# Spreading the scan's keys and queries on ScalarE, and a projection whose centring moves to TensorE

## The chip, the cores and the metric

The kernel runs on one core of one Trainium2 chip. The metric is the device time of one execution in microseconds (us). Engines are named as the profile names them: PE (TensorE matmul), PEld (its weight loads), DVE (VectorE), ACT (ScalarE), POOL (GpSimd), SP (SyncE, which here only issues DMAs; SPq is its queue).

## The reference, cut to what matters

An image `x` of 256 channels by 112 x 112 goes through four layers: a window-attention gate with a group norm, a gated sum of max pools, a recurrent token mixer, and a 4x4 blur added to the image. The change lies in the third layer. Its scan, per head of 32 channels (`HD`) and per chunk of 16 tokens (`CS`):

```python
def step(carry, inp):
    W1c, b1c = carry
    xq, xk, xv, et = inp
    Z1 = xk @ W1c + b1c
    grad = _ln_l2_bwd(Z1, xv - xk, g, bb)
    Attn1 = jnp.tril(xq @ xk.swapaxes(-1, -2))
    b1_bar = b1c - jnp.tril(et) @ grad
    Z1_bar = xq @ W1c - et * Attn1 @ grad + b1_bar
    last_eta = et[..., -1, :, None]
    W1n = W1c - (last_eta * xk).swapaxes(-1, -2) @ grad
    b1n = b1c - (last_eta * grad).sum(-2, keepdims=True)
    return ((W1n, b1n), xq + _ln(Z1_bar, g, bb, EPS_IN))
```

`XQ` and `XK` are projections of the layer-normed tokens with a rotary embedding, `XV` a projection without one, `et` a learning rate from a sigmoid of a fourth projection. All 784 chunks are in sequence; 8 heads go side by side.

## The kernel before

Stages follow one another with a barrier between: gate and load, max pools, `project_tokens`, `scan`, `finish_tokens`, `filter_image`. Two of them change.

`project_tokens` makes, for each of 98 tiles of 128 tokens: queries (to `q_dram`), transposed keys and queries (`kqT_dram`), and scan rows of key, target and rate (`row_dram`). Every engine runs its own list of steps per turn; the helper `skewed` (L502) runs turn i with step s = i - lag and wraps two turns into a hardware loop, so that the waits count with registers. Buffers are double (p = s % 2). The steps of a tile, with line and lag:

- ACT `normalise` (lag 0, L743/L745): normed tokens `xf` and squares `sq`. PE `project` (lag 1, L788 to L793): the projection, the mean, the mean square.
- DVE `mean`, `minus_variance`, `variance` (lag 2, L840 to L849), POOL `deviation` (lag 2, L694: power -0.5), DVE `keys_queries` and `values_rates` (lag 2, L874, L879: PSUM to SBUF with scale and bias), POOL `rotate` (lag 3, L699 times cosine, L706 the sum) and DVE `first_halves`, `second_halves` (lag 2, L885, times sine).
- lag 4: PE `turn_over` (L801/L802, transposes), ACT `rate` (L734 sigmoid, L737 keys' rows) and `features` (L752), DVE `scaled_keys` (L854), `less_values` (L858), `target_sums` (L862), `centre` (L866): key times weight, less value, less its mean over the head.
- lag 5: POOL `target` (L711: times the rate). SP stores: `store_q` (L665, lag 4), `store_scan` (lag 5: features L670, rows L674).

`rotate` may not overwrite its buffer before the store of queries two tiles earlier has landed: `stored(pool, q_stored, p, h)`.

`scan` runs the 784 chunks as 98 tiles of 8, all unrolled. Chunk n's chain is PE L1182 into `z`, DVE L1306 to L1325 (with ACT's square root L1108), and PE again. PE also makes the next tile's products from `kqE`, the keys and queries spread into blocks by head: POOL `spread` (L1038, four operations of 128x256 a tile), from what a DMA loaded. POOL also makes `rates` (L1031) and `masked` (L1046) once and four times a tile. ACT has per chunk L1108, L1097, L1118, L1119, and in some chunks a copy (L1075, L1085, L1092).

## Time and profile before

| | us |
|---|---|
| median of 3 runs (lowest, highest) | 3086.82 (3080.41, 3088.03) |
| the profiled execution | 3085.58 |
| its span | 3083.8 |
| gate, load and max pools | 0 to 563 |
| projection: set up, loop | 563 to 612, 612 to 1115 |
| scan | 1134 to 2697 |
| finish and filter | to 3083.8 |

Over the span PE is busy 69%, DVE 86%, ACT 44%, POOL 36%. These are averages over stages with different limits; what a change is worth is read from its own stage. A row of a timeline gives start, duration, engine, line, operation, out<-in, and in brackets how long the engine stood idle before and what released it.

### The profile page before, as it was taken

What the parts mean: (1) busy time and instruction counts of PE and PEld (TensorE: products, weight loads), DVE (VectorE), ACT (ScalarE), POOL (GpSimd) and SP (SyncE); (2) the same over time, 40 slices, a digit from 0 to 9 for tenths busy, and PEclk for the clock granted to TensorE, in tenths of its full rate; (3) what the DMA queues carried; (4) which work ended last, traced back from release to release, by engine and by line L of the source; (5) the groups of instructions that cost most, each with busy time, mean ns of one, the idle gap of its engine ahead of it and who ended that gap; (6) DMA issues with size and microseconds to landing.
All of it is one profiled execution on the core that took longest, in us unless ns stands there. A gap on an engine that the chain in (4) does not pass through costs nothing. (4 is left out here: it accounts for less than half of the span.)

```text
span 3083.8 us, 125791 instructions
## 1 busy us (share of the span) xinstructions
PE 2121.3 (69%) x49112; PEld 1486.9 (48%) x49112; DVE 2655.1 (86%) x10562; ACT 1350.3 (44%) x4849; POOL 1103.9 (36%) x1329
## 2 busy tenths in 40 slices
PE   1000000277777759999999999999999999947889
PEld 1000000144444436666666666666666666623379
DVE  6999999789999978888888888888888888869966
ACT  5100200055555535555555555555555555435455
POOL 0000000078888853333333333333333333245400
PEclk9555555599999965555555555555555555567889
DMA  4000000123333322222222222222222222143212
GB/s 172 0 0 0 0 0 0 56 107 139 131 139 131 137 94 48 47 48 45 48 48 48 47 45 48 48 48 47 46 47 48 48 49 48 35 143 129 72 73 102
DMA packets 379986, 197.29 MB, mean 64 GB/s; under 512 B 260016, under 2 KB 349368, under 8 KB 378296
## 3 DMA queue, kind: packets, MB, share of 16 engines
q1 hardware_dynamic: 378216, 189.41, 21.6%
q8 instruction: 376, 6.16, 0.8%
q14 instruction: 162, 1.33, 0.1%
q10 hardware_dynamic: 1232, 0.39, 0.1%
HBM read 98.14 MB, written 91.52 MB: 62 GB/s over the span
## 5 line engine op out<-in xcount | busy, mean ns | idle before, releaser
L1046 POOL TENSOR_TENSOR scan_lhs<-scan_raw_sb,scan_pair_mask 128x128 f32<-128x128 f32 x392 | 172.8, 461 | 940.3 <-ACT scan_raw_sb L1085 940.3
L1108 ACT ACTIVATE scan_sc_root<-scan_st 128x1 f32<-128x1 f32 x784 | 159.0, 203 | 693.1 <-DVE scan_st L1308 693.1
L1038 POOL TENSOR_SCALAR scan_kq_blocks<-scan_kq_compact,constants 128x256 f32<-128x256 f32 x392 | 358.7, 929 | 9.3 <-DMA scan_kq_compact<-dram_kq_features 9.2
L1161 PE MATMUL scan_zbar_ps<-scan_grad_sum,constants 32*32 32x128 f32 x1568 | 358.4, 406 | 0.0
L764 PE MATMUL ps_qk<-constants,proj_w_nat 128*128 128x128 f32 x8 | 2.2, 434 | 500.1 <-DMA proj_b_row<-in_ttt_b_dram 500.1
L1182 PE MATMUL scan_z_ps<-scan_grad,scan_lhs_scaled 32*32 32x32 f32 x6264 | 257.6, 246 | 123.0 <-DVE scan_grad L1325 111.4
L1188 PE MATMUL scan_w_ps<-scan_grad,scan_lhs_scaled 32*64 32x32 f32 x6264 | 341.9, 299 | 0.0
L460 DVE SCALAR_TENSOR_TENSOR pool<-pool,limits 128x12768 f32<-128x12768 f32 (+2 forms) x24 | 322.1, 13422 | 2.4 <-POOL pool L398 1.6
L1118 ACT ACTIVATE scan_lhs_scaled<-scan_lhs,scan_sc_rq 128x128 f32<-128x128 f32 x784 | 315.0, 402 | 7.7 <-DVE scan_sc_rq L1313 0.6
L1306 DVE CUSTOM_DVE_ANT_0 scan_sc_y<-scan_z_ps,scan_g_lr 128x32 f32<-128x32 f32 x784 | 150.1, 191 | 149.5 <-PE scan_z_ps L1182 132.2
L1177 PEld LDWEIGHTS scan_zbar_ps<-scan_w_state,scan_kq_blocks 64*32 64x32 f32 x6272 | 154.8, 136 | 237.4 <-issue 224.7
L1188 PEld LDWEIGHTS scan_w_ps<-scan_grad,scan_lhs_scaled 32*64 32x64 f32 x6264 | 237.3, 199 | 50.0
L1177 PE MATMUL scan_zbar_ps<-scan_w_state,scan_kq_blocks 64*32 64x32 f32 x6272 | 260.2, 248 | 0.0
L1157 PE MATMUL scan_z_ps<-scan_grad_sum,constants 32*32 32x32 f32 x6272 | 258.6, 246 | 0.2 <-issue 0.2
L1182 PEld LDWEIGHTS scan_z_ps<-scan_grad,scan_lhs_scaled 32*32 32x32 f32 x6264 | 152.5, 134 | 207.8 <-DVE scan_grad L1325 188.4
L1170 PE MATMUL scan_z_ps<-scan_w_state,scan_kq_blocks 64*32 64x32 f32 x6272 | 246.7, 239 | 0.1
L1195 PE MATMUL scan_zbar_ps<-scan_grad,scan_lhs_scaled 32*32 32x32 f32 x6272 | 242.7, 236 | 0.3 <-DVE scan_grad L1325 0.3
L764 PEld LDWEIGHTS ps_qk<-constants,proj_w_nat 128*128 128x128 f32 x8 | 1.4, 216 | 500.2 <-DMA proj_b_row<-in_ttt_b_dram 500.2
L1325 DVE SCALAR_TENSOR_TENSOR scan_grad<-scan_sc_zc,scan_sc_e,scan_sc_m 128x32 f32<-128x32 f32 x784 | 213.5, 272 | 28.8 <-DVE scan_sc_e L1321 0.9
L1321 DVE CUSTOM_DVE_ANT_0 scan_sc_junk<-scan_z_ps,scan_sc_m,scan_sc_rq 128x32 f32<-128x32 f32 x784 | 196.8, 251 | 28.4
L1119 ACT ACTIVATE scan_sc_rate<-scan_last_rate,scan_sc_rq 128x1 f32<-128x1 f32 x784 | 219.0, 279 | 0.0
L1318 DVE SCALAR_TENSOR_TENSOR scan_sc_m<-scan_rows,scan_sc_root,scan_sc_yc 128x32 f32<-128x32 f32 x784 | 215.9, 275 | 2.0 <-ACT scan_sc_root L1108 1.4
(294 smaller groups left out, 5740.6 us busy)
## 6 DMA issues: line engine op xcount, KB each, us to landing
dram_scan_rows<-proj_row SPq DMA_DIRECT2D x98, 272.0 KB, 2.1
scan_rows<-dram_scan_rows SPq DMA_DIRECT2D x784, 34.0 KB, 2.1
dram_kq_features<-proj_kqT SPq DMA_DIRECT2D x98, 256.0 KB, 2.1
scan_kq_compact<-dram_kq_features SPq DMA_DIRECT2D x196, 128.0 KB, 2.5
image<-in_x_dram SPq DMA_DIRECT2D x8, 1568.0 KB, 20.1
dram_q_tokens<-proj_qk_rotated SPq DMA_DIRECT2D x98, 128.0 KB, 1.7
dram_scan_outputs<-scan_zbar SPq DMA_DIRECT2D x784, 16.0 KB, 1.6
fin_z<-dram_scan_outputs SPq DMA_DIRECT2D x14, 896.0 KB, 5.0
```

The costliest lines, as they stand in the source:

```text
L460: step(nc.vector.scalar_tensor_tensor(out=at(1 - b, 0, 0, r, c), in0=at(b, o, 0, r, c) if rows else at(b, 0, o, r, c), scalar=k.limits[:, ...
L1038: nc.gpsimd.tensor_scalar(kqE[:, p, :, :, j // 2, j % 2, :], kqc[:, j // 2, :, p * CH:(p + 1) * CH, :], k.chan_head[:, j % 2:j % 2 + 1], N ...
L1118: nc.scalar.activation(lhs_s[:, n % 2, :], lhs[:, p, n, :], ACT.Copy, scale=rq[:]).then_inc(lhs_ready, 1)
L1119: nc.scalar.activation(rate_s[:], last_rate[:], ACT.Copy, scale=rq[:]).then_inc(rate_ready, 1)
L1157: nc.tensor.matmul(out[rows_of(r)], k.pair_ones[rows_of(r)], gsum[rows_of(r), w % (2 * CH), :], start=True, stop=False)
L1161: last = nc.tensor.matmul(zb_ps[half][rows_of(r), 0:HALF * HD], k.pair_ones[rows_of(r)], gsum[rows_of(r), at:at + HALF, :].rearrange("p n ...
L1170: last = nc.tensor.matmul(out[rows_of(r)], kqE[half, p, r // 2, n, 0].rearrange("p h t -> p (h t)"), wsb[half, w, r // 2, :], start=False, ...
L1177: nc.tensor.matmul(zbar(n)[rows_of(r)], kqE[half, p, r // 2, n, 1].rearrange("p h t -> p (h t)"), wsb[half, w, r // 2, :], start=False, st ...
L1182: last = nc.tensor.matmul(out[rows_of(r)], pairs[rows_of(r)], grads[rows_of(r)], start=False, stop=True)
L1188: last = nc.tensor.matmul(w_ps[half, r // 2 * 512:r // 2 * 512 + HD], lhs_s[rows_of(r), n % 2, 2 * PW:], grad[rows_of(r), n % 2, :], start ...
L1195: last = nc.tensor.matmul(zbar(n)[rows_of(r)], lhs_s[rows_of(r), n % 2, PW:2 * PW], grad[rows_of(r), n % 2, :], start=(n % HALF == 0), sto ...
L1318: nc.vector.scalar_tensor_tensor(out=m[:], in0=u, scalar=root[:], in1=yc[:], op0=ALU.mult, op1=ALU.add).then_inc(m_ready, 1)
```

## The change

The projection: the loop is unrolled (`in_step`), so waits are on constants. The centring over each head is folded into the weights of the values and into a small matrix `centred`, by which PE multiplies the transposed keys (`centred_keys`); DVE then subtracts the values straight from PSUM. Four DVE steps on the keys become one, and the variance takes two instructions, its square sum read from PSUM. `rotate` is split: `cosines` stands last in POOL's turn, with lag 2. ACT copies rows, then features, then normalises. Value and row buffers become triple. SP's order is rows, queries, features. A further 1 KB load (`gcol`) and ten more set-up instructions on DVE are added.

The scan: POOL's `spread` goes to ACT, in chunks 1 to 3 of each tile (one, two and one operation).

```diff
-                skewed(sp, [(4, store_q), (5, store_scan)], TILES)
+                in_step([(5, store_rows), (4, store_q), (4, store_features)], TILES)
...
-                skewed(pool, [(5, target), (2, deviation), (3, rotate)], TILES)
+                in_step([(2, deviation), (3, rotate), (5, target), (2, cosines)], TILES)
...
-                skewed(act, [(4, rate), (0, normalise), (4, features)], TILES)
+                in_step([(4, rate), (4, features), (0, normalise)], TILES)
...
+                def centred_keys(s, p, h):
+
+                    pe.wait_ge(kqT_ready, s + 1)
+                    reused(pe, uc_ready, s)
+                    for g in range(2):
+                        last = nc.tensor.matmul(pu[p][:, g * P:(g + 1) * P], kqT[:, p, g * P:(g + 1) * P], centred[:, g, :],
+                                                start=True, stop=True)
+                    last.then_inc(gk_done, 1)
+
+                in_step([(4, turn_over), (1, project), (4, centred_keys)], TILES)
...
+                def less_values(s, p, h):
+                    dve.wait_ge(gk_done, s + 1)
+                    reused(dve, row_ready, s)
+                    nc.vector.tensor_tensor(u1[:, p, :], pu[p][:, 0:C], vt[:, s % 3, 0:C], ALU.subtract).then_inc(uc_ready, 1)
...
+                in_step([(5, less_values), (2, keys_queries), (2, values_rates), (2, first_halves), (2, second_halves),
+                         (1, mean), (1, variance)], TILES)
...
-                            pool.wait_ge(w_updated, T * CH + 2)
-                        spread(T + 1, 1 - p)
+                            pool.wait_ge(grad_ready, T * CH)
...
+                def spread(T, p, j):
+
+                    act.wait_ge(kq_loaded[p], kq_in(T))
+                    nc.scalar.activation(kqE[:, p, :, :, j // 2, j % 2, :], kqc[:, j // 2, :, p * CH:(p + 1) * CH, :], ACT.Copy,
+                                         scale=k.chan_head[:, j % 2:j % 2 + 1]).then_inc(kqE_ready, 1)
...
+                        if n in (1, 2, 3) and T < TILES - 1:
+                            if n == 1:
+                                act.wait_ge(w_updated, T * CH + 2)
+                            for j in ((0,), (1, 2), (3,))[n - 1]:
+                                spread(T + 1, 1 - p, j)
```

POOL's queue in the projection, one turn of the loop before (in brackets the semaphores waited on; `q_stored1` is the landed store of queries):

```order
L711 TENSOR_TENSOR proj_row<-proj_u,proj_row 128x8x32 [waits lr_ready,uc_ready]
L694 TENSOR_TENSOR proj_st<-proj_st,proj_minus_half 128x1 [waits var_ready]
L699 ISA [waits pqk_ready]
L699 TENSOR_TENSOR proj_rope_a<-proj_qk,proj_rope 128x512
L543 ISA [waits ropeB_ready,ropeA_ready]
L706 TENSOR_TENSOR proj_qk_rotated<-proj_rope_a,proj_rope_b 128x512 [waits k_copied,gk_ready,kqT_done,q_stored0]
```

and a turn and a half of the same queue after:

```order
L680 TENSOR_TENSOR proj_rstd<-proj_st,proj_minus_half 128x1 [waits var_ready]
L693 TENSOR_TENSOR proj_qk_rotated<-proj_rope_a,proj_rope_b 128x512 [waits kqT_done,q_stored0,k_copied,ropeB_ready,ropeA_ready]
L698 TENSOR_TENSOR proj_row<-proj_u,proj_row 128x8x32 [waits lr_ready,uc_ready]
L685 TENSOR_TENSOR proj_rope_a<-proj_qk,proj_rope 128x512 [waits pqk_ready]
L680 TENSOR_TENSOR proj_rstd<-proj_st,proj_minus_half 128x1 [waits var_ready]
L693 TENSOR_TENSOR proj_qk_rotated<-proj_rope_a,proj_rope_b 128x512 [waits kqT_done,q_stored1,k_copied,ropeB_ready,ropeA_ready]
```

The sum (now L693) stands ahead of the target (L698), and between a target and the next sum lie the cosines (L685) and the power (L680).

SP's queue from the projection's first store on, before (stores of queries, features, rows; `x2` are the queries of tiles 0 and 1):

```order
L665 DMA dram_q_tokens<-proj_qk_rotated 128x256 [waits rope_ready] x2
L670 DMA dram_kq_features<-proj_kqT 128x512 [waits kqT_ready]
L674 DMA dram_scan_rows<-proj_row 128x544 [waits row_ready,k_copied]
L665 DMA dram_q_tokens<-proj_qk_rotated 128x256 [waits rope_ready]
L670 DMA dram_kq_features<-proj_kqT 128x512 [waits kqT_ready]
```

and after:

```order
L647 DMA dram_q_tokens<-proj_qk_rotated 128x256 [waits rope_ready]
L652 DMA dram_kq_features<-proj_kqT 128x512 [waits kqT_ready]
L658 DMA dram_scan_rows<-proj_row 128x544 [waits row_ready,k_copied]
L647 DMA dram_q_tokens<-proj_qk_rotated 128x256 [waits rope_ready]
L652 DMA dram_kq_features<-proj_kqT 128x512 [waits kqT_ready]
```

Before, the queries of tile s+2 follow the rows of tile s; now the queries of tile s+1 do, and the rows wait for the target that POOL makes in the same turn.

ACT's queue in the scan after, from chunk 1 of a tile into chunk 2 (square root, copy of the state, scaled left sides, rate, then the spreads):

```order
L1064 ACTIVATE scan_kq_blocks<-scan_kq_compact,constants 128x16x16 [waits kq_loaded1,w_updated]
L1099 ACTIVATE scan_sc_root<-scan_st 128x1 [waits scan_stat]
L1086 COPY scan_w_state<-scan_w_ps 128x64 [waits w_updated]
L1109 ACTIVATE scan_lhs_scaled<-scan_lhs,scan_sc_rq 128x128 [waits scan_zbar_added,scan_rq]
L1110 ACTIVATE scan_sc_rate<-scan_last_rate,scan_sc_rq 128x1
L1064 ACTIVATE scan_kq_blocks<-scan_kq_compact,constants 128x16x16 [waits kq_loaded1] x2
```

The rows L1064 are new on ACT and stand ahead of the next chunk's square root; before, the other four rows of a chunk follow one another here.

## Rows read from the trace of the kernel before

**Rows 1.** Busy time by stage: projection loop, then scan; columns in the first line

```profile
core 0: us, PE busy (x) PEld busy (x) DVE busy (x) ACT busy (x) POOL busy (x), PEclk, DMA share, GB/s
612.00:1115.00 503.00, 360.28 (x1568) 240.92 (x1568) 454.44 (x1079) 258.29 (x682) 393.12 (x392) 0.98 0.35 130
1134.00:2697.00 1563.00, 1438.34 (x45748) 1014.52 (x45736) 1325.37 (x8621) 814.87 (x3767) 584.81 (x876) 0.50 0.22 46
```

**Rows 2.** Timeline of one turn of the projection: POOL, two DVE operations, one store

```profile
899.30 1.27 POOL L699 TENSOR_TENSOR proj_rope_a<-proj_qk,proj_rope 128x512 f32<-128x512 f32 x1
900.04 0.82 DVE L858 TENSOR_TENSOR proj_u<-proj_u,proj_vt 128x256 f32<-128x256 f32 x1
900.89 1.42 POOL L706 TENSOR_TENSOR proj_qk_rotated<-proj_rope_a,proj_rope_b 128x512 f32<-128x512 f32 x1 [0.32 <-POOL proj_rope_a L699]
...
902.67 0.74 POOL L711 TENSOR_TENSOR proj_row<-proj_u,proj_row 128x256 f32<-128x256 f32 x1 [0.36 <-DVE proj_u L866]
...
903.55 0.43 DVE L854 TENSOR_TENSOR proj_u<-proj_qk_rotated,proj_g_row 128x256 f32<-128x256 f32 x1
903.63 0.33 SPq L674 DMA_DIRECT2D dram_scan_rows<-proj_row  x1
903.70 0.68 POOL L694 TENSOR_TENSOR proj_st<-proj_st,proj_minus_half 128x1 f32<-128x1 f32 x1 [0.28 <-DVE proj_st L849]
...
904.35 1.27 POOL L699 TENSOR_TENSOR proj_rope_a<-proj_qk,proj_rope 128x512 f32<-128x512 f32 x1
```

**Rows 3.** Groups by line, 700 to 1100 us: DVE steps that stay

```profile
L885 DVE TENSOR_TENSOR proj_rope_b<-proj_qk,proj_rope 128x256 f32<-128x256 f32 x160 | 65.9, 412 | 0.0
...
L874 DVE SCALAR_TENSOR_TENSOR proj_qk<-ps_qk,proj_st,proj_proj_bias 128x512 f32<-128x512 f32 x81 | 60.8, 751 | 22.3 <-POOL proj_st L694 18.0
...
L879 DVE SCALAR_TENSOR_TENSOR proj_vt<-ps_v,proj_st,proj_proj_bias 128x264 f32<-128x264 f32 x80 | 38.2, 478 | 0.0
...
L844 DVE SCALAR_TENSOR_TENSOR proj_st<-proj_st 128x1 f32<-128x1 f32 x80 | 31.9, 398 | 2.8
```

**Rows 4.** Timeline of PE in that turn: its first and last group

```profile
902.44 0.32 PE L801 MATMUL ps_t<-constants,proj_qk_rotated 128*128 128x128 f32 x1 [1.31 <-POOL proj_qk_rotated L706]
...
905.54 0.50 PE L793 MATMUL ps_v<-proj_wc,proj_sq 128*128 128x1 f32 x4
```

**Rows 5.** DMA issues: count, KB each, median us to landing

```profile
dram_scan_rows<-proj_row SPq DMA_DIRECT2D x98, 272.0 KB, 2.1
...
dram_q_tokens<-proj_qk_rotated SPq DMA_DIRECT2D x98, 128.0 KB, 1.7
```

**Rows 6.** Timeline of the projection's last turns: the sum on POOL

```profile
1110.84 1.32 POOL L706 TENSOR_TENSOR proj_qk_rotated<-proj_rope_a,proj_rope_b 128x512 f32<-128x512 f32 x1
```

**Rows 7.** Timeline of the projection's set-up: DVE

```profile
573.19 0.48 DVE L811 TENSOR_SCALAR proj_lnb<-constants,proj_ln_b 128x128 f32<-128x128 f32 x2 [10.18 <-DMA proj_b_row<-in_ttt_b_dram]
...
611.46 0.75 DVE L832 TENSOR_TENSOR proj_wc<-proj_wc,proj_g_row 128x256 f32<-128x256 f32 x2
```

**Rows 8.** All starts of L1306 (min/median/max ns, first and last start)

```profile
L1306 DVE CUSTOM_DVE_ANT_0 scan_sc_y<-scan_z_ps,scan_g_lr x784: 177/192/192, 1134.5 to 2696.0; 128x32 f32<-128x32 f32 x196
```

**Rows 9.** Timeline of one scan tile, DVE: first operation of chunks 1 to 6

```profile
2015.48 0.19 DVE L1306 CUSTOM_DVE_ANT_0 scan_sc_y<-scan_z_ps,scan_g_lr 128x32 f32<-128x32 f32 x1 [0.16 <-PE scan_z_ps L1182]
...
2017.60 0.19 DVE L1306 CUSTOM_DVE_ANT_0 scan_sc_y<-scan_z_ps,scan_g_lr 128x32 f32<-128x32 f32 x1
...
2019.71 0.19 DVE L1306 CUSTOM_DVE_ANT_0 scan_sc_y<-scan_z_ps,scan_g_lr 128x32 f32<-128x32 f32 x1 [0.16 <-PE scan_z_ps L1182]
...
2021.71 0.19 DVE L1306 CUSTOM_DVE_ANT_0 scan_sc_y<-scan_z_ps,scan_g_lr 128x32 f32<-128x32 f32 x1 [0.16 <-PE scan_z_ps L1182]
...
2023.61 0.19 DVE L1306 CUSTOM_DVE_ANT_0 scan_sc_y<-scan_z_ps,scan_g_lr 128x32 f32<-128x32 f32 x1 [0.17 <-PE scan_z_ps L1182]
...
2025.59 0.19 DVE L1306 CUSTOM_DVE_ANT_0 scan_sc_y<-scan_z_ps,scan_g_lr 128x32 f32<-128x32 f32 x1 [0.24 <-PE scan_z_ps L1182]
```

**Rows 10.** Timeline of the same tile, POOL

```profile
2016.03 3.63 POOL L1038 TENSOR_SCALAR scan_kq_blocks<-scan_kq_compact,constants 128x256 f32<-128x256 f32 x4
2019.64 0.62 POOL L1031 TENSOR_TENSOR scan_g_lr<-scan_g,scan_rows 128x256 f32<-128x256 f32 x1
```

**Rows 11.** Timeline of ACT: two key copies at the scan's start, then chunks 4 and 5

```profile
1125.49 0.91 ACT L1075 ACTIVATE scan_lhs<-scan_rows,scan_key_head 128x256 f32<-128x256 f32 x2 [11.53 <-DMA scan_rows<-dram_scan_rows]
...
2022.83 0.49 ACT L1075 ACTIVATE scan_lhs<-scan_rows,scan_key_head 128x256 f32<-128x256 f32 x1
...
2024.00 0.20 ACT L1108 ACTIVATE scan_sc_root<-scan_st 128x1 f32<-128x1 f32 x1 [0.67 <-DVE scan_st L1308]
```

More of the change, by code:

```diff
@@ L499, in rope_table @@
     return np.ascontiguousarray(full.reshape(TILES, P, 2 * HD).transpose(1, 0, 2))
-def skewed(eng, stages, n, tail=0):
-    most = max(lag for lag, _ in stages)
-    def turn(i, m, odd):
-        for lag, stage in stages:
-            back = odd - lag
-            if not isinstance(i, int) or 0 <= i - lag < n:
-                stage(i - lag, back % 2, m + back // 2)
-    lead = (most + 3) // 2 * 2
-    for i in range(lead):
-        turn(i, i // 2, i % 2)
-    with eng.Fori(lead // 2, (n - tail) // 2) as m:
-        turn(2 * m, m, 0)
-        turn(2 * m + 1, m, 1)
-    for i in range(n - tail, n + most):
-        turn(i, i // 2, i % 2)
 def in_step(stages, n):
@@ L546 @@
 PROJ = 3 * C + HEADS
+ROOT_EPS = float(np.sqrt(LN_EPS))
 class ChannelNorm:
@@ L680, in _ @@
                     sp.wait_ge(kqT_stored[p], 8 * TILES)
-                    sp.wait_ge(row_stored[p], 8 * TILES)
+                for b in range(3):
+                    sp.wait_ge(row_stored[b], len(range(b, TILES, 3)) * 16)
             @block.gpsimd
@@ L693, in deviation, with cosines @@
                     pool.wait_ge(var_ready, s + 1)
-                    nc.gpsimd.tensor_tensor(st[:, p, 3:4], st[:, p, 2:3], half[:], ALU.pow).then_inc(rstd_ready, 1)
-                def rotate(s, p, h):
+                    nc.gpsimd.tensor_tensor(rstd[:, p:p + 1], st[:, p, 3:4], half[:], ALU.pow).then_inc(rstd_ready, 1)
+                def cosines(s, p, h):
                     pool.wait_ge(qk_ready, s + 1)
@@ L826, in _ @@
                 values = slice(2 * C, 3 * C)
-                nc.vector.tensor_tensor(bias[:, values], bias[:, values], b_row[:], ALU.subtract).then_inc(shifted, 1)
-                dve.wait_ge(shifted, 1)
-                nc.vector.tensor_tensor(bias[:, values], bias[:, values], g_row[:], ALU.mult)
+                step = Steps(dve, prep_step)
+                step(nc.vector.tensor_tensor(bias[:, values], bias[:, values], b_row[:], ALU.subtract))
+                step(nc.vector.tensor_tensor(bias[:, values], bias[:, values], g_row[:], ALU.mult))
+                step(nc.vector.tensor_reduce(out=bsum[:], in_=heads(bias[:, values]), op=ALU.add, axis=AX.X))
+                nc.vector.scalar_tensor_tensor(out=heads(bias[:, values]),
+                                               in0=bsum[:].rearrange("p (h o) -> p h o", o=1).broadcast_to([P, HEADS, HD]),
+                                               scalar=-1.0 / HD, in1=heads(bias[:, values]), op0=ALU.mult, op1=ALU.add)
                 dve.wait_ge(w_done, CT)
                 for t in range(CT):
-                    last = nc.vector.tensor_tensor(wc[:, t, values], wc[:, t, values], g_row[:], ALU.mult)
+                    step(nc.vector.tensor_tensor(wc[:, t, values], wc[:, t, values], g_row[:], ALU.mult))
+                    step(nc.vector.tensor_reduce(out=wsum[:, t, :], in_=heads(wc[:, t, values]), op=ALU.add, axis=AX.X))
+                    nc.vector.scalar_tensor_tensor(out=heads(wc[:, t, values]),
+                                                   in0=wsum[:, t, :].rearrange("p (h o) -> p h o", o=1).broadcast_to([P, HEADS, HD]),
+                                                   scalar=-1.0 / HD, in1=heads(wc[:, t, values]), op0=ALU.mult, op1=ALU.add)
+                for g in range(CT):
+                    last = nc.vector.tensor_scalar(centred[:, g, :], k.head_centre[:], gcol[:, g:g + 1], U_SCALE,
+                                                   ALU.mult, ALU.mult)
                 last.then_inc(w_target, 1)
@@ new lines, in less_values @@
+                def less_values(s, p, h):
+                    dve.wait_ge(gk_done, s + 1)
+                    reused(dve, row_ready, s)
+                    nc.vector.tensor_tensor(u1[:, p, :], pu[p][:, 0:C], vt[:, s % 3, 0:C], ALU.subtract).then_inc(uc_ready, 1)
+                def variance(s, p, h):
+                    dve.wait_ge(stat_step, s + 1)
+                    nc.vector.scalar_tensor_tensor(out=st[:, p, 3:4], in0=st[:, p, 0:1], scalar=st[:, p, 1:2],
+                                                   in1=pv[p][:, C + HEADS + 2:C + HEADS + 3],
+                                                   op0=ALU.mult, op1=ALU.add).then_inc(var_ready, 1)
@@ L1033, in rates @@
                                             ALU.mult).then_inc(g2_ready, 1)
-                def spread(T, p):
-                    pool.wait_ge(kq_loaded[p], kq_in(T))
-                    for j in range(4):
-                        nc.gpsimd.tensor_scalar(kqE[:, p, :, :, j // 2, j % 2, :], kqc[:, j // 2, :, p * CH:(p + 1) * CH, :],
-                                                k.chan_head[:, j % 2:j % 2 + 1], None, ALU.mult).then_inc(kqE_ready, 1)
                 def masked(T, p, half):
@@ L1051, in masked @@
                     last.then_inc(pair_ready, 1)
-                spread(0, 0)
                 rates(0, 0)
@@ L1097, in state_out @@
                     nc.scalar.copy(wsb[:, c % 2, :, :], w_ps[:].rearrange("p (g d) -> p g d", g=2)[:, :, 0:HD]).then_inc(w_copied, 1)
+                for j in range(4):
+                    spread(0, 0, j)
                 for h in range(2):
```

94 lines of the change are left out of this document (39 added, 55 removed).

## The prediction

> **What bounds the kernel now.** Stages first, then one turn of the projection, then one tile of the scan. The change touches 503 us of projection loop and 1563 us of scan [rows 1].
>
> In the projection a turn takes 5.05 us (L699 starts at 899.30 and again at 904.35, [rows 2]). DVE is busy 90% of the loop (454.44 of 503) and POOL 78% (393.12) [rows 1], but part of both is waiting for the other. The subtraction L858 takes 0.82 us while POOL works, and L854, of the same shape, 0.43; and L858 ends (900.86) 0.29 after POOL's L699 does (900.57) [rows 2]. So a DVE operation with two operands in SBUF waits there for POOL's operation to end, and POOL's next one waits for it: the sum L706 takes 1.42 in the turn, 1.32 in the thin last turns [rows 2, 6]. DVE and POOL run as one chain, and the four key steps of DVE are part of it.
>
> In the scan the floor of a chunk is the chain DVE, PE, DVE: 1.90 us where nothing disturbs it (2021.71 to 2023.61), 1.98 in the chunks in which PE also makes products (to 2025.59) [rows 9]. Five chunks of the first and three of the second kind make 15.44 us a tile. Measured: from the first start at 1134.5 to the last at 2696.0 there are 783 chunks [rows 8], 1.994 each, 15.95 a tile. The 0.51 us too much lies where POOL works: the chunks beside `spread` (2016.03 to 2019.66, [rows 10]) take 2.12 and 2.11, the one beside `rates` 2.00 [rows 9].
>
> **The change, part by part. Projection.** DVE loses L854, L862, L866 and a statistics step. What stays is 0.75 + 0.48 + 2 x 0.41 + 0.40 [rows 3], about 0.2 for the mean (not in the rows; it lies between nothing and L844's 0.40), and the new subtraction, which reads PSUM and one SBUF operand: 0.43 if like L854, 0.82 if like L858. I take 0.43, since L879 has the same kinds of operands on 264 columns and takes 0.48 [rows 3]. The sum is 3.1 us, so DVE is no longer the bound.
>
> The Trainium skill, page "SBUF — State Buffer", section "Who interferes with whom", says that a VectorE instruction with two SBUF inputs contends with GpSimd and one with a single SBUF input does not. The projection's rows agree; in the scan DVE loses less beside `spread` than a full block for each 0.9 us operation would cost, and there the measurement decides.
>
> Three chains are left.
>
> (a) POOL: 0.68 + 1.42 + 0.74 + 1.27 = 4.1 us [rows 2]; DVE's two L885 can still get between its operations, which makes 4.1 to 4.4.
>
> (b) PE: 902.44 to 906.04 is 3.6 us [rows 4]. `centred_keys` adds two matmuls of 128 columns, four passes. The nearest row is L793, four passes of one column, 0.50 [rows 4]; if each pass took as long as L801's 0.32 without overlap, 0.85 would be reached with some waiting ahead. PE comes to 4.1 to 4.45.
>
> (c) A chain that the new order closes through SP. POOL makes the target of tile s; SP then stores the rows of s and, behind them, the queries of s+1; POOL's sum of s+3, which writes the same buffer, may not start before those queries have landed; and the target of s+1 stands behind that sum. Between target and sum POOL has only cosines and power, 1.27 + 0.68 = 1.95 us. The chain: from the target's end (903.41) to the rows' issue (903.63) 0.22; the rows' issue 0.33 and some 0.07 between issues; queries to landing 1.7 [rows 2, 5]. That is 2.3, more than the 1.95 that cover it. If the queries must also let the rows pass, they land later: rows take 2.1 to land and queries 1.7 for 144 KB less [rows 5], so 128 KB cost some 0.36, and the queries land 2.1 + 0.36 = 2.46 after the rows' issue; the chain is then 2.7. Sum and target add 1.42 + 0.74 (or 1.32 + 0.74, [rows 6]). A turn is thus 4.36 to 4.84 us by (c).
>
> The Trainium skill, page "DMA: Bandwidth & Descriptors", section "Queues, rings and completion order", says that on each DMA engine a queue's descriptors are consumed in ring order. By that rule the upper value, 4.84, would hold; no run here shows it yet. It is the rule that speaks against this order of SP's stores.
>
> The three are close, and a late engine in one delays the others, so I take 4.65 us a turn, 0.40 less. 503 / 5.05 = 99.6 turns give 40 us; bounds 4.36 (69 us) and 5.05 (nothing).
>
> The unrolling takes register arithmetic out of the queues; the wait for it is inside the durations already, and I give it nothing. ACT (51% busy, [rows 1]) hides its new order, the third buffers only loosen waits.
>
> Set-up: ten DVE instructions more before the first projection, after L832 (0.75 for two, [rows 7]). By 0.38 to 0.43 each that is 3.8 to 4.3 us, less what POOL and ACT prepare beside; DVE and PE also wait for one more small load behind the one that releases L811 at 573.19 [rows 7], 0 to 1 us. I take 4. Projection: 36 us gained.
>
> **Scan.** Without `spread` POOL keeps `rates` (0.62 us a tile, [rows 10]), which costs about 0.10 in its chunk (2019.71 to 2021.71 against 1.90, [rows 9]) or up to twice that, since it can now start elsewhere, and `masked`. Of the 0.51 us a tile I take off 0.29, 28 us over 98 tiles. Bounds: 0.10 (10 us) if `rates` grows as costly as the spread was, 0.51 (50 us) if all goes.
>
> What ACT takes on must fit before the next square root. One copy of 128x256 takes 0.49 and two together 0.91 [rows 11], so a second costs 0.42. In chunk 4, which has one such copy already, ACT then stands idle 0.67 before the next root [rows 11]. With two, as the new chunk 2 has, 0.25 is left. It fits, and PE needs the blocks only in chunk 4, two chunks later. The wait on the state that `spread` brings to ACT was passed a moment before by L1097. At the scan's start four spreads cost at most 4 x (0.91 - 0.42) = 2 us less on ACT than on POOL; I count nothing.
>
> **Sum.** The profiled execution takes 3085.58, 1.24 less than the median. 3085.6 - 36 - 28 = 3021.6; beside the median, 3023.
>
> **The rivals.** (1) The queries land in time: the chain (c) is hidden by the 1.95 us, since landing counts from the issue and SP's handoff may shrink without registers. Then POOL and PE set the turn at 4.3: 75 - 4 + 28 = 99 us, time 2988. For it: 2.3 is not far over 1.95. Against: every term is a measured one.
>
> (2) The chain (c) is longer than both estimates and the kernel gets slower. The features' store follows at once in the same queue, so three stores of 656 KB share the engines where they were spread over the turn. The point: a turn of 5.05 + 24 / 99.6 = 5.29, that is 3.13 us from target to sum in place of 2.3 to 2.7. At 3.5 the turn is 5.66: 61 us lost, 4 more for set-up, 28 gained, 3124. Against it: rows of 272 KB land in 2.1 [rows 5].
>
> (3) ACT is late in chunk 2: if a spread costs there what it costs POOL (3.63 / 4 = 0.91 us, [rows 10]), two take 1.82 where 0.67 + 0.49 = 1.16 are free, and the root is 0.66 late in each tile, 65 us; from 3023 that makes 3088, and the scan is slower than before. Against: ACT's copies of this shape take 0.49 [rows 11].
>
> **How the numbers follow.** Forecast 0.57 (2995 to 3050), rival 1 0.20, rival 2 0.07, rival 3 0.08, between them 0.08. The range, 2985 to 3062, holds the forecast and rival 1 and leaves out rivals 2 and 3. About 0.3% (9 us) is what a measurement of this kernel can tell from no change: faster by more 0.87, within 0.06, slower 0.07.
>
> **What would show it.** In the new profile: POOL's sum idle before it, released by the DMA of queries, 0.3 to 0.8 us a turn (chain c), or no such wait and POOL above 93% busy (rival 1). DVE's subtraction at 0.43. The scan's chunks 1 to 3 near 1.90 to 2.0, POOL's spread gone, ACT idle 0.2 to 0.3 before the root of chunk 3. I am wrong if the turn stays at 5.05, or if L1318 waits for the root in chunk 3.

## The result, and the profile after

The changed kernel takes 3070.08 us (median of 4 runs, 3067.11 to 3072.80) against 3086.68 for the kernel before (3080.41 to 3088.03): a ratio of 0.9946, 95% interval 0.9934 to 0.9959. That is 16.6 us gained where some 64 were forecast, and it lies above the range of 2985 to 3062. The direction was right, the size was not. The profiled execution has a span of 3069.5 us, 14.3 less than before.

Where the 14.3 us are, by the timelines of both kernels:

| stretch | before | after | gained | forecast |
|---|---|---|---|---|
| start to POOL's first sum | 624.40 | 623.86 | 0.5 | -4 (set-up) |
| first to last sum (97 turns) | 486.44 | 477.92 | 8.5 | 40 |
| last sum to the scan's first chunk | 23.62 | 25.09 | -1.5 | 0 |
| first to last chunk of the scan | 1561.51 | 1554.02 | 7.5 | 28 |
| rest | 387.83 | 388.61 | -0.8 | 0 |

Busy time of the two stages after (columns as in [rows 1], the same stretches):

```profile
612.00:1115.00 503.00, 420.12 (x1960) 288.16 (x1960) 345.88 (x697) 265.83 (x679) 382.67 (x393) 0.95 0.36 132
1134.00:2697.00 1563.00, 1438.25 (x45603) 1013.69 (x45604) 1298.62 (x8581) 958.34 (x4137) 231.73 (x485) 0.50 0.23 47
```

In the projection DVE fell from 454 to 346 us, as meant, yet the loop is hardly shorter: nothing is busy all the time any more. In the scan POOL fell from 585 to 232 and ACT rose from 815 to 958. One turn of the projection on POOL and SP, answering [rows 2]:

```profile
900.21 1.27 POOL L693 TENSOR_TENSOR proj_qk_rotated<-proj_rope_a,proj_rope_b 128x512 f32<-128x512 f32 x1 [1.01 <-ACT proj_row L722]
...
901.43 0.82 POOL L698 TENSOR_TENSOR proj_row<-proj_u,proj_row 128x256 f32<-128x256 f32 x1
...
902.21 1.45 POOL L685 TENSOR_TENSOR proj_rope_a<-proj_qk,proj_rope 128x512 f32<-128x512 f32 x1
902.32 0.32 SPq L658 DMA_DIRECT2D dram_scan_rows<-proj_row  x1
...
902.68 0.43 SPq L647 DMA_DIRECT2D dram_q_tokens<-proj_qk_rotated  x1
...
903.62 0.54 POOL L680 TENSOR_TENSOR proj_rstd<-proj_st,proj_minus_half 128x1 f32<-128x1 f32 x1
...
904.94 1.26 POOL L693 TENSOR_TENSOR proj_qk_rotated<-proj_rope_a,proj_rope_b 128x512 f32<-128x512 f32 x1 [0.78 <-ACT proj_row L722]
```

The sum stands idle 0.78 to 1.01 us before it starts. The row names ACT, whose L722 was done long before; what came last is the landing of the queries: in 93 of the 95 turns from the fourth sum on, the sum starts 0.21 us after it. The chain (c) can be read off: the target L698 ends at 902.25, the rows are issued at 902.32, the queries at 902.68, and the next sum starts 2.26 later, at 904.94. The groups of 700 to 1100 us, answering [rows 3], and the DMA issues, answering [rows 5]:

```profile
L876 DVE TENSOR_TENSOR proj_rope_b<-proj_qk,proj_rope 128x256 f32<-128x256 f32 x162 | 146.8, 945 | 0.0
L863 DVE SCALAR_TENSOR_TENSOR proj_qk<-ps_qk,proj_rstd,proj_proj_bias 128x512 f32<-128x512 f32 x81 | 60.8, 751 | 111.1 <-POOL proj_rstd L680 111.1
...
L852 DVE TENSOR_TENSOR proj_u<-ps_u,proj_vt 128x256 f32<-128x256 f32 x81 | 33.9, 419 | 0.4 <-issue 0.2
```

```profile
L693 POOL TENSOR_TENSOR proj_qk_rotated<-proj_rope_a,proj_rope_b 128x512 f32<-128x512 f32 x81 | 105.1, 1297 | 84.3 <-ACT proj_row L722 68.7 <-DVE proj_rope_b L876 9.9 <-issue 5.7
```

```profile
dram_scan_rows<-proj_row SPq DMA_DIRECT2D x98, 272.0 KB, 2.1
...
dram_q_tokens<-proj_qk_rotated SPq DMA_DIRECT2D x98, 128.0 KB, 2.1
```

POOL waits 84.3 us in 81 turns, all of it before the sum. The subtraction L852 takes 0.42 as forecast. Queries now land in 2.1 us (1.7 before) since they follow the rows at once.

Most turns take 4.7 to 4.8 us (median 4.78), but 20 of 97 take more than 5.1, and 16 of these stand six turns apart; the mean is 4.93. In 13 of them SP's issue of the queries takes 1.0 to 1.7 us in place of 0.43. In all 20 the queries land late, 2.9 to 3.9 us behind the rows' issue against 2.4 to 2.6 in the others; that holds also for the five whose row names DVE's halves L876, which are those of the next tile. One of the 13:

```profile
884.80 1.27 POOL L693 TENSOR_TENSOR proj_qk_rotated<-proj_rope_a,proj_rope_b 128x512 f32<-128x512 f32 x1 [0.80 <-ACT proj_row L722]
...
886.91 0.32 SPq L658 DMA_DIRECT2D dram_scan_rows<-proj_row  x1
887.28 1.29 SPq L647 DMA_DIRECT2D dram_q_tokens<-proj_qk_rotated  x1
...
890.27 1.47 POOL L693 TENSOR_TENSOR proj_qk_rotated<-proj_rope_a,proj_rope_b 128x512 f32<-128x512 f32 x1 [1.51 <-ACT proj_row L722]
```

The DMA view names what else was moved then. It has packets of a kind that it calls `instruction`, by their name pieces of program, of 16 KB (q8) and 8 KB (q14). From 626 to 1110 us there are these, in the kernel before and then after:

```profile
q14 instruction: 3, 0.02, 0.0%
```

```profile
q8 instruction: 16, 0.26, 0.2%
q14 instruction: 24, 0.20, 0.1%
```

In each of the 20 long turns one of them is moved between the rows' issue and the landing of the queries, in the 75 others from the fourth sum on this happens three times. In the turn shown a q8 packet starts at 887.2, 0.1 us ahead of the long issue. So the long turns come together with the loading of the written-out program. No run took these packets away alone: that they are the cause is not shown.

In the scan the mean lengths of a tile's first four chunks (starts of L1302, tiles 2 to 95) were 1.93, 2.02, 2.01, 2.12 us and are now 2.07, 1.95, 1.92, 2.05: the chunks beside the old spread are shorter as forecast, and chunk 0, which nobody had named, is longer. Chunks 4 to 7 are unchanged. The extreme case, the start of tile 93:

```profile
2600.94 0.89 SPq L976 DMA_DIRECT2D scan_kq_compact<-dram_kq_features  x2
...
2602.48 0.19 DVE L1302 CUSTOM_DVE_ANT_0 scan_sc_y<-scan_z_ps,scan_g_lr 128x32 f32<-128x32 f32 x1 [0.22 <-PE scan_z_ps L1178]
...
2605.48 0.44 PE L1142 MATMUL scan_raw_ps<-scan_kq_compact,scan_kq_blocks 64*32 64x32 f32 x16 [2.07 <-DMA scan_kq_compact<-dram_kq_features]
...
2605.99 0.28 ACT L1074 ACTIVATE scan_raw_sb<-scan_raw_ps 128x128 f32<-128x128 f32 x1 [2.20 <-PE scan_raw_ps L1142]
...
2606.36 0.19 DVE L1302 CUSTOM_DVE_ANT_0 scan_sc_y<-scan_z_ps,scan_g_lr 128x32 f32<-128x32 f32 x1 [2.14 <-PE scan_z_ps L1178]
```

Chunk 0 takes 3.88 us. ACT waits 2.20 for PE's products L1142, and these 2.07 for the load of keys and queries two tiles on, which SP issued only in the last chunk of the tile before.

### The profile page after: what moved, and what is told of

The parts are those of the page before. It is cut to its first block and busy times, and to the rows that moved or that the text cites. A ratio compares the mean times of both kernels' runs of the same rounds, so it can differ in the third digit from the quotient of the medians.

```text
span 3069.5 us, 123916 instructions
## 1 busy us (share of the span) xinstructions
PE 2184.8 (71%) x49504; PEld 1536.0 (50%) x49504; DVE 2526.3 (82%) x10178; ACT 1508.2 (49%) x5241; POOL 738.3 (24%) x938
## 5 line engine op out<-in xcount | busy, mean ns | idle before, releaser
L1302 DVE CUSTOM_DVE_ANT_0 scan_sc_y<-scan_z_ps,scan_g_lr 128x32 f32<-128x32 f32 x784 | 149.6, 191 | 155.6 <-PE scan_z_ps L1178 144.4
L1321 DVE SCALAR_TENSOR_TENSOR scan_grad<-scan_sc_zc,scan_sc_e,scan_sc_m 128x32 f32<-128x32 f32 x784 | 203.7, 260 | 28.9 <-DVE scan_sc_e L1317 1.1
L1329 DVE SCALAR_TENSOR_TENSOR scan_grad_sum<-scan_grad,scan_sc_rate,scan_grad_sum 128x32 f32<-128x32 f32 x735 | 191.8, 261 | 27.2 <-DVE scan_grad L1321 0.9
L1314 DVE SCALAR_TENSOR_TENSOR scan_sc_m<-scan_rows,scan_sc_root,scan_sc_yc 128x32 f32<-128x32 f32 x784 | 204.2, 260 | 2.0 <-ACT scan_sc_root L1099 1.7
```

The costliest lines, as they stand in the source:

```text
L1314: nc.vector.scalar_tensor_tensor(out=m[:], in0=u, scalar=root[:], in1=yc[:], op0=ALU.mult, op1=ALU.add).then_inc(m_ready, 1)
L1321: nc.vector.scalar_tensor_tensor(out=grad[:, n % 2, :], in0=zc[:], scalar=e[:], in1=m[:], op0=ALU.mult, op1=ALU.subtract).then_inc(grad_re ...
```

## The experiments

Each run changes one thing. Times are medians; ratios are to the kernel before. A turn is the distance of two POOL sums, a tile eight chunks of the scan.

| kernel | us | ratio, 95% interval | turn median, mean | tile |
|---|---|---|---|---|
| before | 3086 to 3088 | | 5.04, 5.02 | 15.95 |
| after | 3070.08 | 0.9946, 0.9934 to 0.9959 | 4.78, 4.93 | 15.88 |
| queries_first | 2971.72 | 0.9623, 0.9607 to 0.9639 | 3.93, 3.93 | 15.91 |
| qkr_three | 2975.59 | 0.9633, 0.9617 to 0.9649 | 3.93, 3.93 | 15.89 |
| queries_last | 3124.35 | 1.0123, 1.0090 to 1.0156 | 5.28, 5.46 | 15.91 |
| stores_looped | 3093.27 | 1.0022, 1.0013 to 1.0032 | 5.16, 5.17 | 15.85 |
| before_unrolled | 3157.06 | 1.0224, 1.0207 to 1.0241 | 5.77, 5.74 | 15.99 |
| pool_looped | 3092.86 | 1.0020, 1.0010 to 1.0029 | 5.05, 5.07 | 16.01 |
| scan_alone | 3076.05 | 0.9965, 0.9950 to 0.9979 | 5.04, 5.01 | 15.82 |
| copy_first | 3061.22 | 0.9918, 0.9901 to 0.9934 | 4.77, 4.94 | 15.79 |
| kq_first | 3063.05 | 0.9930, 0.9908 to 0.9952 | 4.79, 4.93 | 15.78 |
| both_first | 2960.18 | 0.9583, 0.9567 to 0.9599 | 3.93, 3.93 | 15.75 |
| pool_spread_both | 2982.76 | 0.9661, 0.9645 to 0.9677 | 3.93, 3.93 | 15.97 |
| rates_thin | 2946.03 | 0.9545, 0.9529 to 0.9561 | 3.93, 3.93 | 15.59 |

**The chain over SP: queries_first.**

```diff
-                in_step([(5, store_rows), (4, store_q), (4, store_features)], TILES)
+                in_step([(4, store_q), (5, store_rows), (4, store_features)], TILES)
```

> The changed kernel with SP's stores in another order: in each turn the queries' store is issued ahead of the rows' store, the features last as before. Theory A (the chain over SP sets the turn: target, rows' store, queries' store, their landing, POOL's sum): the queries are now issued one POOL operation after the sum that makes them, so the sum two turns on no longer waits; the turn falls from 4.93 us (mean) to POOL's own 4.1 to 4.4, and the long turns of 5.3 to 5.9 go too, because SP's late issue has slack: 50 to 75 us less than the changed kernel's 3070, that is 2995 to 3020. Theory B (POOL and DVE hold each other up by themselves and the wait for the queries only fills time that would be lost anyway): the turn stays at 4.6 to 4.9, 3055 to 3070. In A POOL's idle time before the sum goes from 0.75 us a turn to under 0.1; in B it is named with DVE as what released it.

98 us less than the changed kernel, by one exchange in a list. The turn on POOL and SP:

```profile
899.69 0.45 SPq L647 DMA_DIRECT2D dram_q_tokens<-proj_qk_rotated  x1
...
900.67 1.27 POOL L693 TENSOR_TENSOR proj_qk_rotated<-proj_rope_a,proj_rope_b 128x512 f32<-128x512 f32 x1
...
901.90 0.81 POOL L698 TENSOR_TENSOR proj_row<-proj_u,proj_row 128x256 f32<-128x256 f32 x1
...
902.67 1.44 POOL L685 TENSOR_TENSOR proj_rope_a<-proj_qk,proj_rope 128x512 f32<-128x512 f32 x1
902.78 0.32 SPq L658 DMA_DIRECT2D dram_scan_rows<-proj_row  x1
...
903.62 0.45 SPq L647 DMA_DIRECT2D dram_q_tokens<-proj_qk_rotated  x1
...
904.09 0.54 POOL L680 TENSOR_TENSOR proj_rstd<-proj_st,proj_minus_half 128x1 f32<-128x1 f32 x1
```

No POOL row has a bracket: its four operations follow one another without a pause, and no turn is above 3.95. POOL is the bound at 3.93. Theory A holds, and gave more than it promised. The landing itself is no quicker (2.3 us in the median, 2.1 in the changed kernel). What the exchange changes is which queries follow the rows of tile s: those of s+2, as in the kernel before, and not those of s+1. Each tile's queries are so issued a turn earlier, and land 2.6 us (median) ahead of the sum that waits for them.

**The same wait taken away by a buffer: qkr_three.**

```diff
-        qkr = sb("qk_rotated", [P, 2, 2 * C])
+        qkr = sb("qk_rotated", [P, 3, 2 * C])
...
-                    stored(pool, q_stored, p, h)
-                    reused(pool, t_done, s)
-                    reused(pool, k_copied, s)
+                    if s >= 3:
+                        pool.wait_ge(q_stored[s % 3], s // 3 * 16)
+                        pool.wait_ge(t_done, s - 2)
+                        pool.wait_ge(k_copied, s - 2)
```

> The changed kernel with three buffers for the rotated queries and keys in place of two; SP's order of stores is the changed kernel's, rows, queries, features. Theory A (it is POOL's sum waiting for the landing of the queries that sets the turn, not the stores' order as such): the sum may now start a turn before the landing would hold it, the turn falls to the 3.93 us of the order with the queries first, 2970 to 2980, although SP still issues rows, queries and features close together and some queries' issues still take over 1 us. Theory B (three stores close together are themselves the limit, by their issue or by the transfers): the turn stays above 4.4, 3020 or more.

The turn is 3.93 again, with the stores in the changed kernel's order. So it is POOL's wait for the landing that sets the turn, not the order of stores as such. SP's long issues are all still there, 16 of them, 23.6 us or six turns apart, and cost nothing.

**A longer dose: queries_last.**

```diff
-                in_step([(5, store_rows), (4, store_q), (4, store_features)], TILES)
+                in_step([(5, store_rows), (4, store_features), (4, store_q)], TILES)
```

> The changed kernel with SP's stores in the order rows, features, queries. A dose test of the chain over SP: the queries are now issued one more store later, 0.43 to 0.5 us, and land behind 256 KB more. Theory A: the whole delay goes into the turn, 4.78 + 0.45 to 0.8 = 5.2 to 5.6 us, 40 to 80 us on 3070, 3110 to 3150, slower than the kernel before. Theory B (the turn has slack somewhere between SP and POOL): within 15 us of 3070. It also shows what the long issues of every sixth turn belong to: if to the store behind the rows, then the features' issue now takes 1.1 to 1.7 us every 18 stores, and if to the queries, theirs does.

```profile
903.94 1.26 POOL L685 TENSOR_TENSOR proj_rope_a<-proj_qk,proj_rope 128x512 f32<-128x512 f32 x1
904.05 0.32 SPq L658 DMA_DIRECT2D dram_scan_rows<-proj_row  x1
904.42 0.43 SPq L652 DMA_DIRECT2D dram_kq_features<-proj_kqT  x1
904.89 0.45 SPq L647 DMA_DIRECT2D dram_q_tokens<-proj_qk_rotated  x1
...
907.39 1.29 POOL L693 TENSOR_TENSOR proj_qk_rotated<-proj_rope_a,proj_rope_b 128x512 f32<-128x512 f32 x1 [1.68 <-ACT proj_row L722]
```

The queries are issued 0.84 us after the rows, not 0.36, and the sum starts 2.50 after that. The median turn grows by 0.50, the kernel by 54 us, and it is slower than before: the chain has no slack. The long issues move to the features' store, which now stands behind the rows.

**The stores in a loop: stores_looped.**

```diff
-                in_step([(5, store_rows), (4, store_q), (4, store_features)], TILES)
+                in_sixes(sp, [(5, store_rows), (4, store_q), (4, store_features)], TILES)
...
+    with eng.Fori(first // 6, n // 6) as m:
+        for j in range(6):
+            turn(6 * m + j, j)
```

> The changed kernel with only SP's projection stores in a loop of six turns in place of written-out ones; the same stores in the same order. In the changed kernel every sixth turn is long (5.3 to 5.9 us against 4.75), and in those turns SP's issue of the queries' store takes 1.1 to 1.7 us instead of 0.36 to 0.43. Theory A (SP's written-out program is fetched piece by piece and SP stands still at each piece; the chain over SP passes that on): the long turns go, some 15 to 20 of them at 0.6 to 1.1 us each, 10 to 16 us less: 3054 to 3060; register arithmetic may give back up to 0.1 us a turn (10 us). Theory B (the long turns come from the transfers or from another engine's program): they stay, and the time stays within 5 us of 3070.

Both theories missed the time: 23 us more.

```profile
903.66 0.81 POOL L718 TENSOR_TENSOR proj_row<-proj_u,proj_row 128x256 f32<-128x256 f32 x1
...
904.72 0.33 SPq L678 DMA_DIRECT2D dram_scan_rows<-proj_row  x1
905.35 0.33 SPq L667 DMA_DIRECT2D dram_q_tokens<-proj_qk_rotated  x1
```

From the target's end (904.47) to the rows' issue it is 0.25 us and from there to the queries 0.63, against 0.07 and 0.36 written out: what the loop adds on SP lies on the chain, and the mean turn grows by 0.24. The long issues stay, 31 us or six turns apart, as theory B had it. That speaks against the loading of SP's own program (theory A) but does not settle it, as this loop is itself six turns long. The programs of the other engines are still written out here, and all 16 long issues again overlap an `instruction` packet.

**Writing out alone: before_unrolled and pool_looped.** The kernel before, with `skewed` replaced by `in_step` on all five engines, and then with POOL's loop put back.

```diff
-                skewed(pool, [(5, target), (2, deviation), (3, rotate)], TILES)
+                in_step([(5, target), (2, deviation), (3, rotate)], TILES)
```

> The kernel before with nothing changed but that the projection's loops are written out on all five engines (same stages, same order, no registers). It prices the writing-out alone. Theory A (before, SP's issue had slack, so a late issue costs nothing, and the other engines' programs come in time): within 5 us of 3087, turns of 4.92 and 5.05 as before. Theory B (written-out programs stall the engines by themselves): long turns appear as in the changed kernel and the time rises by 10 to 20 us, 3097 to 3107. If the register arithmetic was on the path, it falls instead, by up to 0.1 us a turn, 3077.

> The kernel before with the projection written out on four engines, and POOL alone left in its loop with registers. Written out on all five it took 3157 us, with turns of 5.77. Theory A (POOL's register arithmetic leaves 0.3 us between its cosines and its sum, and in that gap DVE's half L885 gets through; written out, the sum follows after 0.08 us, DVE waits through it, and the turn takes 0.75 us more): the turn returns to 4.9 to 5.1 and the time to 3077 to 3092. Theory B (it is DVE's or SP's registers whose delay helps, or all together): the turn stays at 5.6 to 5.8, 3140 to 3160.

Written out, the kernel before loses 71 us, far more than theory B allowed and by another mechanism: no issue is long, and nearly every turn is 5.77.

```profile
902.60 1.27 POOL L699 TENSOR_TENSOR proj_rope_a<-proj_qk,proj_rope 128x512 f32<-128x512 f32 x1
...
903.33 0.82 DVE L858 TENSOR_TENSOR proj_u<-proj_u,proj_vt 128x256 f32<-128x256 f32 x1
903.95 1.32 POOL L706 TENSOR_TENSOR proj_qk_rotated<-proj_rope_a,proj_rope_b 128x512 f32<-128x512 f32 x1
904.07 1.48 DVE L885 TENSOR_TENSOR proj_rope_b<-proj_qk,proj_rope 128x256 f32<-128x256 f32 x1
```

In the loop POOL paused 0.32 us between cosines and sum [rows 2], and DVE's half L885 started in that pause and took 0.41. Here the sum starts 0.08 after the cosines, L885 comes behind it and takes 1.48, ending 0.28 after the sum. The sum does not wait for the subtraction L858, which runs on until 904.15. With only POOL back in its loop the turn is 5.05 again: it was POOL's loop, and no other engine's, whose delay let DVE in. The Trainium skill, page "SBUF — State Buffer", section "Who interferes with whom", says that the order of issue, not the shape of an operation, decides who blocks; these rows agree, 0.41 against 1.48 us for one operation.

The trace of the kernel before had shown it: its second to fourth turns, which `skewed` writes out ahead of the loop, are 5.73 to 5.76 us long.

```profile
628.59 1.33 POOL L706 TENSOR_TENSOR proj_qk_rotated<-proj_rope_a,proj_rope_b 128x512 f32<-128x512 f32 x1
634.34 1.32 POOL L706 TENSOR_TENSOR proj_qk_rotated<-proj_rope_a,proj_rope_b 128x512 f32<-128x512 f32 x1
640.07 1.32 POOL L706 TENSOR_TENSOR proj_qk_rotated<-proj_rope_a,proj_rope_b 128x512 f32<-128x512 f32 x1
```

**The scan's part alone: scan_alone.** The kernel before with the changed kernel's scan.

```diff
-                        spread(T + 1, 1 - p)
...
+                            for j in ((0,), (1, 2), (3,))[n - 1]:
+                                spread(T + 1, 1 - p, j)
```

> The kernel before with the scan of the changed kernel alone (ACT spreads the keys and queries, everything else as before). Theory A (the parts are independent): the scan's tiles take 15.88 us in place of 15.95, 7 us less over 98 tiles, and the four spreads on ACT ahead of the first chunk cost 1 to 2 us, so 3079 to 3083. Theory B (the spread brings nothing by itself, the difference in the scan came from the projection's new order of stores): 3085 to 3090. The spread's old chunks 1 and 2 should be near 1.92 to 1.95 and chunk 0 at 2.05 to 2.1 with some 15 chunks above 2.3.

10.5 us less than before, a little more than theory A's 4 to 8, so the changed projection accounts for only some 6 of the 16.6. From the last sum to the first chunk it is 23.82 us, 0.2 more than before: the four spreads on ACT at the start cost next to nothing, and most of the 1.5 us lost there is the end of the new projection.

**Why chunk 0 is late: copy_first and kq_first.** The first puts ACT's copy of the outputs ahead of the spread in chunk 3, the second lets SP issue the load of keys and queries ahead of the output stores.

```diff
-                            for j in ((0,), (1, 2), (3,))[n - 1]:
+                            for j in ((0,), (1, 2), ())[n - 1]:
                                 spread(T + 1, 1 - p, j)
                         if n == 3 and T > 0:
                             zbar_out(T - 1, 1 - p, 1)
+                        if n == 3 and T < TILES - 1:
+                            spread(T + 1, 1 - p, 3)
```

```diff
                 def tile(T, p):
                     if T < TILES - 2:
                         sp.wait_ge(raw_done, 2 * T + 2)
                         sp.wait_ge(kqE_ready, 4 * T + 4)
                         load_kq(sp, T + 2, p)
+                    if T > 0:
+                        store_zbar(T - 1, 1 - p)
+                    if T < TILES - 2:
                         sp.wait_ge(grad_ready, (T + 1) * CH)
                         load_rows(sp, T + 2, p)
-                    sp.wait_ge(zb_ready, (T + 1) * 2)
...
```

> The changed kernel with two lines of ACT's turn exchanged in the scan: in chunk 3 the copy of the last tile's outputs stands ahead of the spread, as it stood without a spread before. Theory A (the spread pushes this copy back by 0.5 to 0.6 us, and with it the eight stores and the load of keys and queries behind them, past the point at which chunk 7 of PE wants them): the load is issued 0.5 us earlier, chunk 0 falls from 2.07 us to between 1.92 (the kernel before) and 1.95, 10 to 14 us less, 3056 to 3060. Theory B (the load is late by SP's stores themselves, not by the copy): chunk 0 stays above 2.04, 3066 to 3074.

> The changed kernel with one change in the scan: SP issues the load of the keys and queries of two tiles on before the eight stores of the last tile's outputs, not behind them. Theory A (the scan's first chunk of a tile is late because ACT's spread in chunk 3 pushes back the output copy, the stores behind it and the load behind these, and PE's products of chunk 7 wait for that load): chunk 0 goes from 2.07 us mean back to 1.90 in all tiles, 0.17 x 96 = 16 us less, 3050 to 3057, and the spread of ACT costs nothing any more. Theory B (chunk 0 is late because ACT or POOL comes late with the masked products by its own queue): chunk 0 stays at 2.0 to 2.1 and the time within 4 us of 3070.

| mean over tiles 2 to 95, us | chunk 0 | chunk 1 | chunk 2 | chunk 3 |
|---|---|---|---|---|
| before | 1.93 | 2.02 | 2.01 | 2.12 |
| after | 2.07 | 1.95 | 1.92 | 2.05 |
| copy_first | 1.95 | 1.96 | 1.91 | 2.07 |
| kq_first | 1.92 | 1.97 | 1.91 | 2.10 |
| rates_thin | 1.92 | 1.97 | 1.91 | 1.91 |
| pool_spread_both | 1.92 | 2.02 | 2.01 | 2.13 |

In the changed kernel ACT's copy starts 1.47 us into chunk 3 (median of 92 tiles; 1.14 before), SP issues the load 1.61 us ahead of chunk 7 (1.98 before), and in 30 tiles less than 1.25 ahead (4 before). With the copy first the copy is back at 1.14, the load at 1.91, and 4 tiles are late. Both exchanges bring chunk 0 down and gain 7 to 9 us each, not the 16 that kq_first was to bring, since chunk 3 gives some back. The interval of kq_first overlaps that of the changed kernel, and that of copy_first touches it; the chunks' lengths are what tells them apart.

**The rest of the scan: rates_thin and pool_spread_both.** Both start from both_first. rates_thin leaves out 31 of the 32 columns of POOL's rates, so it computes another result and only prices them; the other moves the spread back to POOL.

```diff
-                    nc.gpsimd.tensor_tensor(g2l[:, p, :, :], g2[:].rearrange("p (o d) -> p o d", o=1).broadcast_to([P, CH, HD]),
-                                            rows[:, p, :, 2 * HD:2 * HD + 1].broadcast_to([P, CH, HD]),
+                    cols = HD if T < 2 else 1
+                    nc.gpsimd.tensor_tensor(g2l[:, p, :, 0:cols], g2[:, 0:cols].rearrange("p (o d) -> p o d", o=1).broadcast_to([P, CH, cols]),
+                                            rows[:, p, :, 2 * HD:2 * HD + 1].broadcast_to([P, CH, cols]),
```

> The kernel with both orders of SP (2960 us), with POOL's rates cut from the third tile on to one of their 32 columns; the other 31 keep the values of the first two tiles, so the work on them is left out. It prices rates in the scan. Theory A (what is left above 15.44 us a tile comes from POOL's rates beside chunk 3): chunk 3 falls from 2.07 to 1.91 to 1.95, 0.12 to 0.16 x 96 = 12 to 15 us less, 2945 to 2949. Theory B (it is ACT's spread and copies or PE's wait that lengthen chunk 3): chunk 3 stays above 2.03, 2956 to 2962.

> The kernel with both orders of SP (2960 us), but with the spread of keys and queries back on POOL as in the kernel before. It prices the move of the spread where the load of keys and queries comes in time. Theory A (each of the two chunks beside POOL's spread takes 0.1 more than without, and chunk 3 0.03 to 0.05 more): 15.95 in place of 15.75 us a tile, 0.2 x 96 = 19 us more, 2975 to 2983. Theory B (the move of the spread brought nothing by itself, only the order of the load did): 2958 to 2965.

Chunk 3 falls from 2.07 to 1.91 without the rates; the tile is 0.16 us shorter, 14 us in all. The spread on POOL costs 15.97 - 15.75 = 0.22 us a tile, 22.6 us in all. Both are theory A.

**Both orders together: both_first.** The diffs of queries_first and kq_first in one kernel.

> The changed kernel with both orders of SP together: in the projection the queries' store ahead of the rows' store, in the scan the load of keys and queries ahead of the output stores. Theory A (the two waits lie in different stages and their gains add): from 2972 another 7 to 10 us off, 2961 to 2966, with turns of 3.93 us and no chunk 0 above 2.3. Theory B (the shorter projection has left the scan's start or its transfers in another state, and only one of the gains shows): 2970 to 2975.

2960.18 us, 0.9583 of the kernel before: the fastest version that computes everything, 110 us below the changed kernel.

## Why the prediction was wrong, step by step

**What failed.** The mechanism of chain (c) was right. Three of the prediction's terms were wrong in size: the turn of chain (c), taken as 4.65 us, the unrolling, put at nothing, with which the long turns come, and the scan's 28 us, which had no term for those who wait behind ACT's new work. They miss by 13, 14 and 20 us.

**The chain (c): right in mechanism, too small in size.** The prediction gave 4.36 to 4.84 us a turn and took 4.65, between its two ends. Measured in the regular turn: 0.07 from target to rows, 0.36 to the queries, 2.26 to the sum, 1.22 until the target starts, 0.82 for it, together 4.73; the median turn is 4.78. The queries do land later behind the rows, so the upper end was the one to take. That is 0.13 x 97 = 13 us. The Trainium skill, page "DMA: Bandwidth & Descriptors", section "Queues, rings and completion order", has descriptors consumed in ring order; by it the prediction had 4.84, and 4.78 agrees with it, though the rows do not tell that order from stores that share the engines.

**The turn before was read too long.** The prediction took 5.05 for all turns, from one of them. They alternate between 4.92 and 5.05, and the mean of 97 is 5.015: 0.035 x 97 = 3 us that were never there to gain.

**"The unrolling ... I give it nothing" was wrong in its reasoning.** The loops' registers were no hidden cost: in the kernel before POOL's gave DVE its pause, worth 0.7 us a turn (before_unrolled, pool_looped), and in the changed kernel SP's would lie on the chain, 0.24 us a turn (stores_looped). The prediction had read that pause as POOL waiting for DVE's subtraction. And the written-out program brings the 40 `instruction` packets with which the long turns come: mean 4.93 against median 4.78, 0.15 x 97 = 14 us. The measured net of the projection holds all three; the sum named none.

**The other chains, and rival 1.** POOL was to take 4.1 to 4.4 and PE 4.1 to 4.45. With the queries out of the way the turn is 3.93, below both, with POOL never idle. That is rival 1's outcome (4.3, 2988), and its reason, that the landing was hidden, did not come true without a change of order or a third buffer.

**Rival 2** set its point too high: slower from a turn of 5.29 on. That credits 24 us for the scan less the set-up, and the scan gave 7.5. stores_looped, with a mean turn of 5.17, is already 7 us slower than before (its interval lies above 1), and queries_last with 5.46 is 37. The changed kernel itself stayed below.

**DVE.** The subtraction takes 0.42 (0.43 forecast), and DVE is no longer the bound. The two halves L876 take 0.95 each in place of 0.41, since they wait beside POOL's sum; that was not in the sum of 3.1 us. It cost nothing where the landing of the queries comes last, which it does in 93 of 95 turns.

**Set-up.** Four us were forecast, for ten more DVE instructions; there are eight more. From the bias step to the first mean it is 619.06 - 608.87 = 10.19 us, against 618.62 - 610.66 = 7.96 before: 2.2. Since the stage ahead happened to end 1.8 earlier in this execution, the first sum is not later at all.

**The scan.** Of 28 us, 7.5 came in the profile (scan_alone as a whole gains 10.5). The term for the spread's move was 0.29 us a tile; where the load is in time it is 0.22 (pool_spread_both), 21 us. The rates cost 0.16, within the 0.10 to 0.20 of the prediction. What was missing is the queue behind ACT's new work: its copy of the outputs, 0.33 later, then eight stores on SP, then the load of keys and queries, then PE's products in chunk 7. This costs 0.15 us in chunk 0. The prediction had looked at ACT's slack before the next root, which holds (rival 3 did not happen: ACT still stands idle for 516.5 us before 779 roots, 0.66 each, against 686.4 before 777), and not at who waits for the copy that the spread pushes back.

**What was left out by all steps together:** three errors (13 and 14 us in the turn, 14 in chunk 0) point the same way, and each is a store or load on SP's queue that is issued or lands late. The range took bounds for each turn but no second effect of the same kind.

## What to carry to other kernels

When several stores share one queue, follow each buffer's release through that queue: a store that is issued behind a late one makes whoever refills its buffer late, and one exchange in the issue order (queries first) was worth 98 us where taking 1.1 us of DVE's busy time out of each turn came with a gain of some 6. When work is added to an engine with slack, name everything queued behind it and every DMA that this releases, not only the next link of the critical chain. And before a loop is written out, look at the turns that are written out already, ahead of it: they show what the order does without registers. Then look in the DMA view for the packets that load the longer program.

## What the runs showed of the hardware that was not expected

Stores that are slow to issue come together with the loading of program. In the fourteen traces 144 of the projection's store issues take more than 0.65 us (mostly 1.0 to 1.7, regularly 0.3 to 0.45), and every one of them overlaps an `instruction` packet; a q8 packet takes about 1.0 us. In `after`, qkr_three and stores_looped these issues stand six turns apart, whether the turn takes 4.9, 3.93 or 5.17 us, and mostly it is the store behind the rows that is long. both_first has the same order of stores as queries_first and the same 3.93 us turn: 15 features' issues are long in the one, a single one of 0.71 us in the other. Most q8 packets start some 0.2 us behind the rows' issue in both_first and 0.8 to 1.5 us ahead of it in queries_first.

A packet need not make an issue long either: before_unrolled has 12 of q8 and no long issue. The q8 packets come every 6.0 turns where PE has 40 matmuls and weight loads a turn and every 7.5 where it has 32 (before_unrolled, pool_looped), so every 240 of them: an estimate from these counts is that they load PE's program. Whether the packet holds the store up stays open; a run with only PE's steps kept in a loop would test it and was not made.

The registers of a loop can help: 0.3 us between two POOL operations let a DVE operation through that otherwise waited 1.07 us for the second of them.
